# Reordering three instruction streams in a graph-attention layer: transposes ahead of the whole aggregate of the node tile before

## The chip, the cores and the metric

The kernel runs on one core of one Trainium2 chip. The metric is the device time of one execution in microseconds (us), as a median over runs. A core has five instruction streams that matter here: TensorE (PE in the profile, with its weight loads as PEld), VectorE (DVE), ScalarE (ACT), GpSimd (POOL) and SyncE (SP), the last two issuing transfers. Each stream runs its own instructions in the order in which the program wrote them, and a semaphore wait in a stream holds back all that stands behind it in that stream.

## The reference: one attention layer on a graph, a KAN feed-forward, a residual and a norm

```python
HW = h @ W
s = HW @ a[:OUT_F, 0];  t = HW @ a[OUT_F:, 0]
e = leaky_relu(s[row] + t[col], 0.2)
m = segment_max(e, row);  ex = exp(e - m[row])
den = segment_sum(ex, row)
agg = segment_sum((ex / den[row])[:, None] * h[col], row)
basis = b_splines(agg, grid)                       # 8 cubic splines per feature
out = silu(agg) @ base_w.T + einsum('nip,oip->no', basis, spline_w)
x = layernorm(x + out)
```

There are 1250 nodes with 512 features each and 21250 edges (`row` and `col` are `src` and `dst` with self loops). `W` is 512 x 512, `a` has 1024 values, `spline_w` is 512 x 512 x 8.

## The kernel before: a count matrix, then dense attention per tile of 128 nodes, then 36 units of matmuls

The graph is turned into dense work. Stage one (0 to about 76 us) builds with one-hot matmuls a count matrix `C` (how many edges run from each of the 1250 source nodes to each other node) and from it a mask `Z`. Meanwhile TensorE makes the two rows `s` and `t`.

Stage two is the one that the change touches. It handles ten tiles of 128 nodes, `j` = 0 to 9 (`NT` is 10). For each tile a chain of steps runs over three engines; each step is a small Python function that emits instructions and waits:

- `greatest(j)` (DVE, line 601) finds the largest `t` over the neighbours of each node; `small(j)` (lines 611 to 620) makes of it the two biases of the exponentials, in five tiny operations.
- `e1(j)` (ACT, line 818) and `e2(j)` (line 825) are two exponentials over 1250 columns. `e1` writes one of three buffers `ex[j % 3]` and waits for the transposes of tile j-3 and for `small(j)`. `e2` writes the one buffer `ex[3]`, so it waits until DVE has read it for tile j-1 (`s_top`).
- `weigh(j)` (DVE, lines 629 and 632) takes the larger of the two, multiplies by the counts and sums: unnormalised attention weights. `inverse(j)` (lines 641 to 645) makes the reciprocal of their sum.
- `turn(j)` (PE, line 1052) is ten transposes of the weights into PSUM; it waits for `weigh(j)` and for `p_low` of tile j-2, its last two blocks for `p_low` of tile j-1.
- `p_high(j)` (ACT, line 833) copies the transposed weights into a rounded 32-bit form `ph`, `p_low(j)` (DVE, line 652) makes the remainder `pl`. `p_low` waits for `p_high`, `p_high` for `turn`.
- `aggregate(j)` (PE, line 1069) is 30 matmuls of 512 columns in three groups of ten: `ph` with the high part of x, `pl` with the high part, `ph` with the low part. They accumulate into one of two PSUM banks; before group one of tile j it waits for `normalise(j-2)`.
- `normalise(j)` (ACT, line 842) multiplies the bank by the reciprocal into `yr`; `back(j)` (PE, line 1079) is four transposes of `yr`, behind `normalise(j)` and behind `evacuate(j-1)`; `evacuate(j)` (ACT, line 849) copies their result into `xt`, the input of stage three.

Tile 0 is cut in two pieces, (0, 0) and (0, 1), so that TensorE can begin early. The order of the steps on each engine is written out by hand, and that order alone decides which wait stands in front of which work.

Stage three (170 us to the end) has 36 units of 30 matmuls each (line 1113). For a unit `u`, `outer(u)` (ACT, lines 865 to 870), `spline(u)` (DVE, lines 695 to 701), `base_high(u)` (ACT, 882 and 884), `base_low(u)` (DVE, 708 and 711) make the moving input, and `low_weights(u)` (DVE, line 593) the low part of the weights, from two transfers: `wh` issued by POOL at line 374 when unit u-3 is done, and `wring` issued by SP at line 286. Units 0 and 1 have their weights long before; the transfers for unit 2 on wait for the last `aggregate`. The stage ends with a residual and a norm.

Of the kernel before, what the change touches and what calls it, by code (L numbers as in the profile page):

```python
# [10 lines left out]
NT = 10  # L11
# [40 lines left out]
def build(nc, x, xT, edges, dstN, WT, a2, baseT, splT, out):  # L52
    with ExitStack() as ctx:
# [165 lines left out]
        def smalls(j):  # L219

            return 5 * j
# [9 lines left out]
        def rows(w):  # L231
            return 128 if w < NT - 1 else LASTP
# [144 lines left out]
        def _(e):  # L377
# [218 lines left out]
            def greatest(j):  # L596
                if j == 0:
                    e.wait_ge(s_trow, 3)
                else:
                    e.wait_ge(s_tmax, j)  # L600
                e.tensor_tensor_reduce(out=scrap[:, 0:N], in0=trow[:, 0:N], in1=Z[:, j, 0:N], scale=1.0, scalar=-BIG,
                                       op0=ALU.subtract, op1=ALU.max, accum_out=tmax[:, j:j + 1]).then_inc(s_tmax, 1)

            def small(j):

                s, t = scol[:, j:j + 1], tmax[:, j:j + 1]
                y, m, r1, r2 = (sm[:, k, j:j + 1] for k in range(4))
                n = smalls(j)
                e.wait_ge(s_tmax, j + 1)
                e.wait_ge(s_scol, 1)  # L610
                e.scalar_tensor_tensor(out=t, in0=t, scalar=-BIG / 10, in1=t, op0=ALU.is_gt, op1=ALU.mult
                                       ).then_inc(s_small, 1)
                e.wait_ge(s_small, n + 1)
                e.tensor_tensor(y, s, t, ALU.add).then_inc(s_small, 1)
                e.wait_ge(s_small, n + 2)
                e.scalar_tensor_tensor(out=m, in0=y, scalar=SLOPE, in1=y, op0=ALU.mult, op1=ALU.max
                                       ).then_inc(s_small, 1)
                e.wait_ge(s_small, n + 3)
                e.tensor_tensor(r1, s, m, ALU.subtract).then_inc(s_small, 1)
                e.scalar_tensor_tensor(out=r2, in0=s, scalar=SLOPE, in1=m, op0=ALU.mult, op1=ALU.subtract  # L620
                                       ).then_inc(s_small, 1)

            def weigh(j, p=0):
                lo, hi = pieces(j)[p]
                b = ex[:, j % 3, lo:hi]
                n = upto(j, p)
                e.wait_ge(s_e1, n)
                e.wait_ge(s_e2, n)
                e.tensor_tensor(b, b, ex[:, 3, lo:hi], ALU.max).then_inc(s_top, 1)  # L629
                e.wait_ge(s_top, n)  # L630
                e.wait_ge(s_cnt, ND)
                e.scalar_tensor_tensor(out=b, in0=b, scalar=1.0, in1=C[:, j, lo:hi], op0=ALU.min, op1=ALU.mult,
                                       accum_out=den0[:, p:p + 1] if j == 0 else den[:, 0, j:j + 1]
                                       ).then_inc(s_p, 1)

            def inverse(j):

                d = den[:, 0, j:j + 1]
                e.wait_ge(s_p, j + 2)
                if j == 0:  # L640
                    e.tensor_scalar(d, den0[:, 0:1], den0[:, 1:2], 1e-30, ALU.add, ALU.max).then_inc(s_den, 1)
                else:
                    e.tensor_scalar(d, d, 1e-30, None, ALU.max).then_inc(s_den, 1)
                e.wait_ge(s_den, j + 1)
                e.reciprocal(den[:, 1, j:j + 1], d).then_inc(s_rden, 1)

            def p_low(j, p=0):
                a, b = blocks(j, p)
                e.wait_ge(s_phi, upto(j, p))
                if j >= 3:  # L650
                    e.wait_ge(s_agg, j - 2)
                e.tensor_tensor(pl[:, j % 3, a:b, :].rearrange("p k r -> p (k r)"), ps_t(j)[:, 128 * a:128 * b],  # L652
                                ph[:, j % 3, a:b, :].rearrange("p k r -> p (k r)").bitcast(F32), ALU.subtract
                                ).then_inc(s_plo, 1)
# [4 lines left out]
            small(1)  # L659
            weigh(0, 0)  # L660
            weigh(0, 1)
            inverse(0)
            p_low(0, 0)
            greatest(2)
            small(2)
            p_low(0, 1)
            weigh(1)
            inverse(1)
            weigh(2)
            inverse(2)  # L670
            p_low(1)
            greatest(3)
            small(3)
            greatest(4)
            small(4)
            for j in range(1, NT - 1):
                p_low(j + 1)
                if j + 2 < NT:
                    weigh(j + 2)
                    inverse(j + 2)  # L680
                if j + 4 < NT:
                    greatest(j + 4)
                    small(j + 4)
                if j in (6, 7):
                    low_weights(j - 6)


            def spline(u):
# [86 lines left out]
        def _(e):  # L775
# [37 lines left out]
            def e1(j, p=0):  # L813
                lo, hi = pieces(j)[p]
                if j >= 3:
                    e.wait_ge(s_t, upto(j - 3, len(pieces(j - 3)) - 1))
                e.wait_ge(s_small, smalls(j + 1) - 1)
                e.activation(ex[:, j % 3, lo:hi], trow[:, lo:hi], ACT.Exp, bias=sm[:, 2, j:j + 1]).then_inc(s_e1, 1)
# [53 lines left out]
            def base_high(u):  # L872
# [10 lines left out]
                else:  # L883
                    e.activation(parts(sh, u), bufs(u)[0], ACT.Relu).then_inc(s_shi, 1)  # L884

            def roots(w0, w1):
                p = rows(w1 - 1)
                a = sd[0:p, w0 % 5:w0 % 5 + w1 - w0]
                e.wait_ge(s_var, w1)
                e.activation(a, a, ACT.Sqrt).then_inc(s_root, 1)  # L890
# [6 lines left out]
                    e.activation(y, y, ACT.Identity, bias=nb[0:p, k:k + 1], scale=sd[0:p, k:k + 1]  # L897
                                 ).then_inc(s_fina, 1)

            for p in range(2):  # L900
                e1(0, p)
                e2(0, p)
            e1(1)
            p_high(0, 0)
            p_high(0, 1)
            e2(1)
            e1(2)
            e2(2)
            p_high(1)
            normalise(0)  # L910
            e1(3)
            e2(3)
            for j in range(1, NT - 1):
                if j == NT - 2:
                    outer(0)
                    base_high(0)
                p_high(j + 1)
                if j < NT - 2:
                    normalise(j)
                    evacuate(j - 1)  # L920
                if j + 3 < NT:
                    e1(j + 3)
                    e2(j + 3)
            e.wait_ge(s_setup, SETUP[f"bias{2 * NP}"])
            outer(1)
            normalise(NT - 2)
            evacuate(NT - 3)
            outer(2)
            base_high(1)
            normalise(NT - 1)  # L930
            evacuate(NT - 2)
# [16 lines left out]
        def _(e):  # L948
# [132 lines left out]

            turn(0, 0)
            turn(0, 1)
            for j in range(NT):
                aggregate(j, 0, 2)
                if j + 1 < NT:
                    turn(j + 1)
                aggregate(j, 2, 3)
                if j:
                    back(j - 1)  # L1090

            def operands(u):
                e.wait_ge(s_shi, u + 1)
# [78 lines left out]
```

## Time and profile before

| | us |
|---|---|
| median of 3 runs | 429.8 |
| the three runs | 430.31, 429.8, 429.67 |
| the profiled execution's own time | 430.31 |
| its span in the trace | 428.5 |
| busy time of PE, DVE, ACT | 399.4, 367.2, 274.0 |

The profile is of one execution. The span runs from the first to the last recorded instruction; 1.8 us of the execution's own time lie around it. Busy time of PE overstates its use, since matmuls are pipelined and their ends are modelled. In the slices of the page each digit is the busy share of a fortieth of the span (10.7 us) in tenths, and PEclk is the clock that TensorE was granted, in tenths of its full 2.4 GHz.

### The profile page before, as it was taken

How to read it: one execution, taken by the hardware profiler on the slowest of the kernel's cores; microseconds unless marked ns; L12 is line 12 of the kernel's file. 1: busy time of each engine (PE TensorE's matmuls, PEld its weight loads, DVE VectorE, ACT ScalarE, POOL GpSimd, SP SyncE). 2: the span in 40 equal slices, each digit the busy share in tenths (PEclk: the TensorE clock that was granted, in tenths of full speed). 3: DMA queues.
4: the chain of work that ended last, by engine and by line, in shares of the span. 5: the costliest groups of instructions: out<-in, count | busy, mean ns of one | idle time of the engine just before them, and what ended most of it. 6: DMA issues, size and time to landing. Idle time of an engine off the chain costs nothing.

```text
span 428.5 us, 5227 instructions
## 1 busy us (share of the span) xinstructions
PE 399.4 (93%) x1881; PEld 306.0 (71%) x1881; DVE 367.2 (86%) x457; ACT 274.0 (64%) x299; POOL 33.1 (8%) x162
## 2 busy tenths in 40 slices
PE   3999995299999999999999999999999999999994
PEld 0436563288888888878778888888777777777772
DVE  7968999997868867799988999989799969999645
ACT  7535675456456659788659586678646785779212
POOL 5100000100000000001100110101011010101000
PEclk9999999589999999999999999999999999999998
DMA  8980000600000000955454636363242346371303
GB/s 265 376 201 2 2 0 0 198 0 2 0 0 2 1 2 6 337 173 144 151 165 134 192 102 194 113 182 89 67 139 50 98 124 194 101 217 50 98 1 115
DMA packets 23452, 45.91 MB, mean 107 GB/s; under 512 B 1831, under 2 KB 2043, under 8 KB 23427
## 3 DMA queue, kind: packets, MB, share of 16 engines
q0 software_dynamic: 11088, 21.44, 18.6%
q1 hardware_dynamic: 12338, 24.14, 17.9%
q8 instruction: 15, 0.25, 0.2%
q14 instruction: 11, 0.08, 0.1%
HBM read 43.02 MB, written 2.56 MB: 106 GB/s over the span
## 4 chain that ended last, share of the span: by engine, by line
PE 54%; issue 29%; DVE 9%; POOL 3%; DMA 3%; ACT 0%; DVEq 0%; POOLq 0%
PE PS L1113 24%; PE PS L1069 17%; PE PS L1013 5%; POOL wh L374 3%; PE PS L1052 3%; DVE still L414 2%; DMA wh<-in_splT 2%; PE PS L989 2%; DVE oh L394 1%; DVE xl L502 1%; PE PS L968 1%; PE PS L1079 1%; DVE wl L593 1%; DMA ei<-in_edges 1%; DVE ex L629 0%
## 5 line engine op out<-in xcount | busy, mean ns | idle before, releaser
L1113 PE MATMUL PS<-wh,s 128*128 128x512 f32 (+1 forms) x720 | 225.2, 392 | 2.3 <-ACT s L884 1.1
L1113 PEld LDWEIGHTS PS<-wh,s 128*128 128x128 f32 (+1 forms) x720 | 133.4, 185 | 36.4 <-ACT s L884 3.5
L1113 PE MATMUL PS<-wl,s 128*128 128x512 f32 (+1 forms) x360 | 141.1, 392 | 0.0
L884 ACT ACTIVATE s<-v 128x1280 fp32r<-128x1280 f32 (+1 forms) x32 | 40.0, 1250 | 63.9 <-DVE v L701 58.9
L1113 PEld LDWEIGHTS PS<-wl,s 128*128 128x128 f32 (+1 forms) x360 | 66.8, 185 | 15.2
L1013 PE MATMUL PS<-oh,still 128*128 128x320 bf16 x304 | 45.4, 304 | 9.9 <-DVE still L414 7.9
L695 DVE SCALAR_TENSOR_TENSOR v<-v,v 128x1280 f32<-128x1280 f32 (+1 forms) x32 | 46.5, 1454 | 4.8 <-ACT v L870 4.8
L1013 PEld LDWEIGHTS PS<-oh,still 128*128 128x128 bf16 x304 | 28.8, 99 | 29.6 <-DVE still L414 9.6
L701 DVE SCALAR_TENSOR_TENSOR v<-v,v 128x1280 f32<-128x1280 f32 (+1 forms) x32 | 46.8, 1461 | 3.3
L711 DVE SCALAR_TENSOR_TENSOR s<-v,s 128x1280 fp32r<-128x1280 f32 (+1 forms) x32 | 46.5, 1454 | 0.6 <-ACT s L884 0.6
L697 DVE SCALAR_TENSOR_TENSOR v<-v,v 128x1280 f32<-128x1280 f32 (+1 forms) x32 | 46.5, 1454 | 0.0
L867 ACT ACTIVATE v<-xt,bias 128x1280 f32<-128x1280 f32 (+1 forms) x32 | 42.9, 1342 | 3.5 <-DVE s L711 2.1
L374 POOL DMA_DIRECT2D wh<-in_splT x32 | 22.8, 714 | 279.8 <-PE PS L1113 170.6
L870 ACT ACTIVATE v<-v,bias 128x1280 f32<-128x1280 f32 (+1 forms) x32 | 42.4, 1326 | 0.0
L868 ACT ACTIVATE v<-xt,bias 128x1280 f32<-128x1280 f32 (+1 forms) x32 | 42.4, 1325 | 0.0
L593 DVE TENSOR_TENSOR wl<-wring,wh 128x1024 fp32r<-128x1024 f32 x24 | 29.2, 1221 | 10.4 <-issue 10.4
L394 DVE TENSOR_TENSOR oh<-im,mk 128x2560 bf16<-128x2560 f16 x21 | 31.0, 1478 | 0.1
L414 DVE TENSOR_TENSOR still<-iq,qk 128x1024 bf16<-128x1024 uint16 (+1 forms) x40 | 25.4, 653 | 5.9 <-PE PS L1013 5.9
L792 ACT CAST C<-PS 128x320 uint16<-128x320 f32 x40 | 17.0, 425 | 20.1 <-PE PS L1013 19.5
L652 DVE TENSOR_TENSOR pl<-PS,ph 128x1280 fp32r<-128x1280 f32 (+2 forms) x11 | 15.1, 1368 | 14.7 <-ACT ph L833 14.7
L1069 PE MATMUL PS<-xh,ph 128*128 128x512 f32 x100 | 27.6, 425 | 0.0
L833 ACT CAST ph<-PS 128x1280 fp32r<-128x1280 f32 (+2 forms) x11 | 12.4, 1132 | 21.4 <-PE PS L1052 21.4
(125 smaller groups left out, 374.4 us busy)
## 6 DMA issues: line engine op xcount, KB each, us to landing
wh<-in_splT POOLq DMA_DIRECT2D x32, 512.0 KB, 4.5
wring<-in_splT SPq DMA_DIRECT2D x21, 512.0 KB, 4.4
xt<-in_xT SPq DMA_DIRECT2D x1, 2500.0 KB, 11.6
xn<-in_x SPq DMA_DIRECT2D x1, 2304.0 KB
xh<-in_x POOLq DMA_DIRECT2D x1, 2304.0 KB, 13.3
out<-xr SPq DMA_DIRECT2D x9, 256.0 KB
wh<-in_baseT POOLq DMA_DIRECT2D x4, 512.0 KB, 5.3
wring<-in_baseT SPq DMA_DIRECT2D x3, 512.0 KB, 4.1
```

The source lines that it names most:

```text
L374: e.dma_start(wh[u % NWS][:, :, :], w_source(u)).then_inc(s_wh[u % NWS], 16)
L695: e.scalar_tensor_tensor(out=ba, in0=bw, scalar=2.0, in1=ba, op0=ALU.subtract, op1=ALU.mult, reverse0=True).then_inc(s_a3, 1)
L697: e.scalar_tensor_tensor(out=bq, in0=bw, scalar=2.0, in1=bq, op0=ALU.subtract, op1=ALU.mult).then_inc(s_b3, 1)
L701: e.scalar_tensor_tensor(out=bw, in0=bq, scalar=2 / 3, in1=ba, op0=ALU.add, op1=ALU.min).then_inc(s_spl, 1)
L711: e.scalar_tensor_tensor(out=parts(sl, u), in0=bufs(u)[0], scalar=0.0, in1=parts(sh, u).bitcast(F32), op0=ALU.max, op1=ALU.subtract).then_ ...
L867: e.activation(bw, agg_in, ACT.Abs, bias=bias[:, q - 1:q], scale=2.5).then_inc(s_abs, 1)
L868: e.activation(bq, agg_in, ACT.Square, bias=bias[:, NP + q - 1:NP + q], scale=2.5 * sq2).then_inc(s_q2, 1)
L870: e.activation(ba, bw, ACT.Square, bias=bias[:, 2 * NP:2 * NP + 1], scale=-sq6).then_inc(s_a2, 1)
L884: e.activation(parts(sh, u), bufs(u)[0], ACT.Relu).then_inc(s_shi, 1)
L1013: m = e.matmul(PS[:, w % 6, 0:MV], still[:, w % RH, v, :], oh[:, (FIRST[w] + v) % (RB * TB), :], start=(v == 0), stop=(v == VIS[w] - 1))
L1069: m = e.matmul(PS[:, 5 + j % 2, :], pp[0:r, j % 3, place(j, t), :], xs[0:r, t, :], start=(i == 0 and t == 0), stop=(i == 2 and t == NT - 1))
L1113: m = e.matmul(PS[0:rows(w), w % 8, :], sx[:, ic, tl * 128:tl * 128 + rows(w)], wx[:, ic, :], start=first and n == 0, stop=last and n == 2)
```

## The change: where each step stands in three streams

No instruction is added or removed and no operand changes. On TensorE `turn(j)` stood between group two and group three of `aggregate(j-1)`, and `back(j-1)` behind `aggregate(j)`; from tile 3 on the order becomes `turn(j)`, `aggregate(j-1)` whole, `back(j-2)`. For tiles 0 to 2 `turn` stays between groups, and `back(0)` comes behind `aggregate(1)`, as before. On DVE `p_low`, `weigh`, `inverse`, `greatest` and `small` are put into another order, and so are `p_high`, `normalise`, `e1`, `e2` and `evacuate` on ACT; there `outer(2)` also moves ahead of `normalise(8)`.

```diff
 (DVE)
             weigh(0, 1)
-            inverse(0)
             p_low(0, 0)
+            p_low(0, 1)
+            weigh(1)
             greatest(2)
             small(2)
-            p_low(0, 1)
-            weigh(1)
+            p_low(1)
+            weigh(2)
+            inverse(0)
             inverse(1)
-            weigh(2)
-            inverse(2)
-            p_low(1)
             greatest(3)
             small(3)
+            p_low(2)
+            weigh(3)
             greatest(4)
             small(4)
-            for j in range(1, NT - 1):
-                p_low(j + 1)
-                if j + 2 < NT:
-                    weigh(j + 2)
-                    inverse(j + 2)
-                if j + 4 < NT:
-                    greatest(j + 4)
-                    small(j + 4)
-                if j in (6, 7):
-                    low_weights(j - 6)
+            for j in range(2, NT):
+                if j > 2:
+                    p_low(j)
+                    if j + 1 < NT:
+                        weigh(j + 1)
+                inverse(j)
+                if j + 3 < NT and j > 1:
+                    greatest(j + 3)
+                    small(j + 3)
+                if j in (7, 8):
+                    low_weights(j - 7)
 (ACT)
             e1(1)
             p_high(0, 0)
             p_high(0, 1)
             e2(1)
+            p_high(1)
             e1(2)
             e2(2)
-            p_high(1)
-            normalise(0)
             e1(3)
-            e2(3)
-            for j in range(1, NT - 1):
-                if j == NT - 2:
+            for j in range(2, NT):
+                if j == NT - 1:
                     outer(0)
                     base_high(0)
-                p_high(j + 1)
-                if j < NT - 2:
-                    normalise(j)
-                    evacuate(j - 1)
-                if j + 3 < NT:
-                    e1(j + 3)
-                    e2(j + 3)
+                p_high(j)
+                normalise(j - 2)
+                if j + 1 < NT:
+                    e2(j + 1)
+                if j + 2 < NT:
+                    e1(j + 2)
+                if j >= 3:
+                    evacuate(j - 3)
             outer(1)
+            outer(2)
             normalise(NT - 2)
             evacuate(NT - 3)
-            outer(2)
             base_high(1)
 (TensorE)
             turn(0, 0)
             turn(0, 1)
-            for j in range(NT):
-                aggregate(j, 0, 2)
-                if j + 1 < NT:
-                    turn(j + 1)
-                aggregate(j, 2, 3)
-                if j:
-                    back(j - 1)
+            aggregate(0, 0, 2)
+            turn(1)
+            aggregate(0, 2, 3)
+            aggregate(1, 0, 2)
+            turn(2)
+            aggregate(1, 2, 3)
+            back(0)
+            for j in range(3, NT + 1):
+                if j < NT:
+                    turn(j)
+                aggregate(j - 1)
+                back(j - 2)
```

## Rows read from the trace of the kernel before

**Rows 1.** The page: PE by slices; chain of waits, stage two (start, us, what).

```profile
PE   3999995299999999999999999999999999999994
...
103.57 0.44 PE PS L1079 x4
...
108.62 1.09 PE PS L1052 x10
...
112.03 0.44 PE PS L1079 x4
...
163.23 6.91 PE PS L1069 x30
```

**Rows 2.** Timeline, the start of stage two (start, us, engine, line, operation).

```profile
74.51 0.30 PE L1037 MATMUL PS<-one_moving,one_still 128*128 128x320 bf16 x1 [2.64 <-DVE one_still L571]
...
83.98 1.14 PEld L1052 LDWEIGHTS PS<-ident,ex 128*128 128x128 f32 x6 [1.10 <-DVE ex L632]
83.99 1.54 PE L1052 MATMUL PS<-ident,ex 128*128 128x128 f32 x6 [0.70 <-DVE ex L632]
...
85.18 4.61 PE L1069 MATMUL PS<-xh,ph 128*128 128x512 f32 x10
...
87.97 1.45 DVE L629 TENSOR_TENSOR ex<-ex 128x1250 f32<-128x1250 f32 x1
...
90.85 0.08 DVE L632 DVE_READ_ACCUMULATOR ex<-ex,C 128x1 f32 x1
...
91.23 1.46 DVE L629 TENSOR_TENSOR ex<-ex 128x1250 f32<-128x1250 f32 x1
...
92.01 1.26 PE L1052 MATMUL PS<-ident,ex 128*128 128x128 f32 x10
...
93.30 1.23 ACT L833 CAST ph<-PS 128x1280 fp32r<-128x1280 f32 x1 [2.50 <-PE PS L1052]
...
94.56 1.49 DVE L652 TENSOR_TENSOR pl<-PS,ph 128x1280 fp32r<-128x1280 f32 x1
...
95.97 1.45 DVE L601 CUSTOM_DVE_ANT_0 scrap<-trow,Z 128x1250 bf16<-128x1250 f32 x1
...
98.30 1.34 ACT L818 ACTIVATE ex<-trow,sm 128x1250 f32<-128x1250 f32 x1 [2.00 <-DVE sm L620]
99.55 1.32 ACT L825 ACTIVATE ex<-trow,sm 128x1250 f32<-128x1250 f32 x1
...
103.61 0.69 ACT L842 ACTIVATE yr<-PS,den 128x512 f32<-128x512 f32 x1 [1.09 <-PE PS L1069]
...
104.19 0.58 ACT L849 COPY xt<-PS 128x512 f32<-128x512 f32 x1
```

**Rows 3.** Windows (busy of each engine, then granted clock), where the clock fell and rose.

```profile
76.00:77.00 1.00, 0.00 (x0) 0.00 (x0) 0.76 (x1) 0.00 (x0) 0.00 (x0) 0.61 0.00 0
...
89.50:90.00 0.50, 0.50 (x3) 0.37 (x2) 0.50 (x1) 0.50 (x1) 0.00 (x0) 0.62 0.00 0
```

**Rows 4.** Timeline, end of stage two and unit 2 (waits in brackets).

```profile
161.64 1.37 ACT L867 ACTIVATE v<-xt,bias 128x1280 f32<-128x1280 f32 x1
...
176.06 1.35 ACT L867 ACTIVATE v<-xt,bias 128x1280 f32<-128x1280 f32 x1
...
185.72 0.47 PE L1113 MATMUL PS<-wh,s 128*128 128x512 f32 x1 [1.04 <-DVE wl L593]
```

**Rows 5.** Timeline of PE alone, 206 to 262 us: the one wait.

```profile
221.34 0.47 PE L1113 MATMUL PS<-wh,s 128*128 128x512 f32 x1 [0.86 <-ACT s L884]
```

**Rows 6.** Timeline of POOL, stage three: issues of `wh`.

```profile
193.09 0.71 POOL L374 DMA_DIRECT2D wh<-in_splT  x1 [7.39 <-PE PS L1113]
200.00 0.71 POOL L374 DMA_DIRECT2D wh<-in_splT  x1 [6.20 <-PE PS L1113]
...
228.73 0.71 POOL L374 DMA_DIRECT2D wh<-in_splT  x1 [7.23 <-PE PS L1113]
235.53 0.71 POOL L374 DMA_DIRECT2D wh<-in_splT  x1 [6.09 <-PE PS L1113]
```

## The prediction on record

> **What bounds the kernel now.** I read the page first and looked where TensorE has no hole: its line of slices shows 9 from 84 us on, apart from the last slice [rows 1]. Then the chain of waits: in stage two it consists of TensorE's pieces alone, end to end. One tile takes 112.47 - 104.01 = 8.46 us there (ends of two `back`): 1.09 for `turn`, 6.91 for the 30 matmuls of `aggregate`, 0.44 for `back`, sum 8.44. The last `aggregate` ends at 170.14 [rows 1]. So no reordering can win anything between 84 and 170 us; it can only open holes there. Any gain must lie after 170 us, where two waits of PE are shown: 1.04 us before unit 2, on `low_weights` [rows 4], and 0.86 us before unit 7, on `base_high` [rows 5]. Last I read the timeline of the start of stage two, for the duration of each step and what follows it on its engine [rows 2].
>
> **Prices of the steps** [rows 2]. `weigh`: 87.97 to 90.93, 2.96. `inverse`: 90.93 to 91.23, 0.30. From the start of `greatest` to the start of the `e1` that needs it: 98.30 - 95.97 = 2.33. `e1` to the next ACT step 1.25, which is 0.09 less than its duration of 1.34; `e2` ends 1.33 after its start. I take `p_high` at 1.23 - 0.09 = 1.14, `normalise` 104.19 - 103.61 = 0.58. A released engine starts 0.03 after its releaser (93.27 to 93.30, 94.53 to 94.56).
>
> **The change, part by part.** Instructions and transfers are the same in number; only their places move, so the sum is made of waits alone.
>
> *Tiles 0 and 1, no price.* `turn(0)` and the first two groups of `aggregate(0)` keep their times. `weigh(1)` is now behind `p_low(0, 1)` but ahead of `greatest(2)`, and it started at 87.97 before; it can only be a little earlier, and `turn(1)` starts at 92.01 as before.
>
> *Tiles 2 and 3, where holes open.* `greatest(2)` and `small(2)` used to run before `weigh(1)`; now they follow it, and `e1(2)` stands behind `p_high(1)`. Reckoned from there: `p_high(1)` 93.30, `e1(2)` 94.44, `e2(2)` 95.69 to 97.02, `weigh(2)` 97.05 to 100.01. `turn(2)` is due at 100.00, so it is met by a hair. But behind `weigh(2)` stand two `inverse` (0.60) and only then `greatest(3)`, at 100.65; it releases `e1(3)` at 102.98. And `e1(3)` stands at the head of ACT: queued behind it are `p_high(2)` (104.23), `normalise(0)` (105.37 to 106.06), `e2(3)` (105.95 to 107.28). TensorE reaches `back(0)` at 103.57 [rows 1] and waits for `normalise(0)` until 106.09: hole one, 2.5 us. It does `back(0)` and then stands before `turn(3)`, for which DVE must first do `weigh(3)`: 107.31 to 110.27. `turn(3)` starts at 110.31: hole two, 3.8 us. Behind that wait stand all further matmuls. Before, `back(0)` had ended at 104.01 and other work followed at once; the rest of the stage is the same work in another order. The loss is 110.31 - 104.01 = 6.3 us.
>
> *Tile 4, and the clock.* `greatest(4)` starts only after `weigh(3)`, at 110.3, so the same chain runs again: `e1(4)` 112.64, `p_high(3)` 113.89, `normalise(1)` 115.03, `e2(4)` 115.61 to 116.94, `weigh(4)` until 119.93. With `turn(3)`, `aggregate(2)` and `back(1)` at full speed TensorE would come to `turn(4)` at 110.31 + 8.44 = 118.75: hole three, 1.2 us. But the clock will have fallen. The granted clock dropped to half within 76 to 77 us (a mean of 0.61 is 0.78 us low, so at 76.2), while TensorE had done nothing since 74.82 [rows 2, 3]: 1.4 us. Hole one alone is longer. It rose again within 89.5 to 90 us (0.62: at 89.9), 5.9 us after unbroken work had begun at 83.99 [rows 2, 3]. At the low clock six transposes took 85.18 - 83.99 = 1.19, so ten 1.98 against 1.09; ten matmuls took 4.61, 0.461 each, against 6.91 / 30 = 0.230 at the full clock [rows 1]. So of 5.9 us, 1.98 is `turn(3)` (0.9 lost), and 3.9 is 8.5 matmuls, each 0.231 longer: 2.0 lost. Sum 2.9. This contains hole three, since TensorE then comes to `turn(4)` at 121.6, after 119.9; it is not added. Bounds: 1.2 if the clock never drops, and 3.2 if it stays low for 4.7 us from the first matmul on (as from 85.18 to 89.9), behind the ten slow transposes: 0.9 + 10.2 x 0.231.
>
> *Tiles 5 to 9, no price, with this cover.* From the start of `turn(j)`: end 1.26, `p_high` at 1.29, `normalise` 2.43, `e2(j+1)` 3.01 to 4.34, `weigh(j+1)` 4.37 to 7.33. `turn(j+1)` is due at 8.44, so 1.1 us of slack; were it gone, each of five tiles would pay. `back(j-2)` finds its `normalise` and `evacuate` done some 2 us ahead. `e1` no longer blocks, as its `small` is a tile ahead. Moving `turn` out from between groups saves 0.02 a tile, nothing.
>
> A place to weigh the notes. Behind the wait that ends at 83.98 the weight load and the transposes start within 0.01 us of each other, so no load was made ahead during the wait; the restarts above are priced so [rows 2]. The Trainium skill, "TensorE: Matmul & The Clock Gate", in the section "Architectural detail: the array is 16× 32×32, not 1× 128×128", says that TensorE's queue can pull weight loads ahead of matmuls in flight; if that worked past a semaphore wait, each hole would be one weight load shorter: by the row's 1.14 us for six, 0.4 us over both at the low clock, and the sum that much smaller, inside the bounds.
>
> *After the last `aggregate`: a gain.* Call its end E. Counted back from E by one `aggregate`, one `back`, one `aggregate` and one `turn` (15.35), `turn(9)` now starts at E - 15.4; `p_high(9)` (1.29 later), `normalise(7)` (1.14) and `evacuate(6)` (0.58, then 0.5) follow and `outer(1)` starts at E - 11.9. Before, it started at 161.64, E - 8.5 [rows 4]: 3.4 us earlier. `outer(3)`, at 176.06 before, should keep this lead, as `outer(2)` is moved up too, and with it `spline(3)` and the `low_weights` on which unit 2 waited. Unit 2, due when its predecessor ends, then does not wait: gain 1.04. After it, units took 200.00 - 193.09 = 6.91 against 6.80 at 228.73 to 235.53 [rows 6], because DVE and ACT, not TensorE, set their pace; with 3 us of lead four such units go at TensorE's pace: 0.4 to 0.5. The 0.86 before unit 7 I leave standing, since its `low_weights` sits behind a transfer that TensorE's own progress releases; it may go too. Gain 1.5, bounds 1.0 and 2.4. Stage three is otherwise the same work.
>
> **Sum.** 6.3 + 2.9 - 1.5 = +7.7 us. In its own frame the profiled execution would go from 430.31 (span 428.5 and 1.8 around it) to 438.0; from the median of 429.8 I get 437.5.
>
> **Rivals.**
> 1. *The clock holds through the holes.* Then hole three is paid instead: 6.3 + 1.2 - 1.5 = +6.0, 435.8. For: 0.44 us of transposes stand between the holes. Against: it fell after 1.4 idle us [rows 2, 3].
> 2. *The clock comes back late*, and `turn(3)` and the whole of `aggregate(2)` run low: 0.9 + 30 x 0.231 = 7.8 in place of 2.9, +12.6, 442.4. For: the rise was seen only once. Against: that once it came within ten matmuls.
> 3. *The later tiles have no slack.* If `weigh(j+1)` ended 1.7 us later than reckoned (PSUM reads of ACT and DVE lengthened by each other), five tiles pay 0.6 each: +10.7, 440.5. Against: durations in the loop hardly vary.
> 4. *Faster.* ACT is not held at `e1(3)`: if `small(3)` were done by about 96.7, everything behind it would be 6.3 us sooner, no hole opens, the clock stays up, and only the tail's gain is left: -1.5 to -2, 428.2. For: TensorE has no wait at all there before. Against: `greatest(3)` cannot start before `weigh(2)`, which needs `e2(2)`, which stands behind `p_high(1)` at 93.30; it would take a chain of 6 us to vanish.
> 5. *Nothing to be seen*: half of the loss is not there and the tail pays the rest back. No row speaks for it.
>
> **Numbers.** My forecast 0.76, rival 1 0.09, rival 2 0.05, rival 3 0.05, rival 4 0.03, rival 5 0.02. The forecast's own range: low 6.3 + 1.2 - 2.4 = +5.1, high 6.3 + 3.2 - 1.0 = +8.5, and 0.3 to 1 us on either side for the links of a chain of nine steps: 434.6 to 439.2. It takes in rival 1 and not rivals 2 and 3. Within 0.2% (0.9 us) counts as the same, which is about what a measurement can tell: faster 0.03, same 0.02, slower 0.95.
>
> **What would show it.** In the changed trace: PE idle 2.5 us before line 1079's first group, released by `normalise`, and 3.8 us before the fourth `turn`, released by line 632; ACT idle before the fourth long `e1`, released by `small`, about 5 us after its `e2(2)`; a granted clock of 0.5 from within hole one until about 116 us, and no other; ten transposes of about 2 us; periods of 8.44 from tile 5 on with no PE wait; no wait of PE before unit 2. The prediction is wrong if `back(0)` doesn't wait, if holes recur after tile 4, or if the tail doesn't start its `outer(1)` some 3 us earlier against the last `aggregate`.

## The result: 437.8 us against 430.0, and the profile after

| | before | after |
|---|---|---|
| median, 4 runs each | 430.02 us (429.67 to 430.31) | 437.76 us (437.09 to 438.13) |
| ratio, 95% interval | | 1.0178 (1.0153 to 1.0203) |
| profiled execution, own time / span | 430.31 / 428.5 us | 438.15 / 436.4 us |

The total came out where it was forecast (437.5). It did so with one term of the sum far off, the gain in the tail, and with misses the other way that made up for it, so the trace has to be read by pieces. First the page: PE's slices and the clock. Before, PE had 9 from 84 us on [rows 1].

```profile
PE   3999994395999999999999999999999999999994
...
PEclk9999999599799999999999999999999999999998
```

The digit 5 in PE's slice 10 (98 to 109 us) is the new idle time, and the 7 in PEclk behind it (109 to 120 us) is the clock's fall. Both lie in stage two. Rows picked from the timeline of the changed kernel, from tile 0 to tile 5, have columns of start, duration, engine, line, operation, and in brackets idle time and its releaser. `turn` is now line 1055, `aggregate` 1072, `back` 1082, `e1` 820, `e2` 827, `p_high` 835, `normalise` 844.

```profile
84.69 1.54 PE L1055 MATMUL PS<-ident,ex 128*128 128x128 f32 x6 [0.70 <-DVE ex L632]
85.89 3.45 PE L1072 MATMUL PS<-xh,ph 128*128 128x512 f32 x10
91.47 1.28 PE L1055 MATMUL PS<-ident,ex 128*128 128x128 f32 x10
92.79 1.23 ACT L835 CAST ph<-PS 128x1280 fp32r<-128x1280 f32 x1 [4.48 <-PE PS L1055]
102.36 1.34 ACT L820 ACTIVATE ex<-trow,sm 128x1250 f32<-128x1250 f32 x1 [5.88 <-DVE sm L620]
103.61 1.21 ACT L835 CAST ph<-PS 128x1280 fp32r<-128x1280 f32 x1
104.71 0.69 ACT L844 ACTIVATE yr<-PS,den 128x512 f32<-128x512 f32 x1
105.29 1.33 ACT L827 ACTIVATE ex<-trow,sm 128x1250 f32<-128x1250 f32 x1
105.45 0.66 PE L1082 MATMUL PS<-ident,yr 128*128 128x128 f32 x4 [2.24 <-ACT yr L844]
106.73 1.46 DVE L629 TENSOR_TENSOR ex<-ex 128x1250 f32<-128x1250 f32 x1 [0.39 <-ACT ex L827]
109.75 2.00 PEld L1055 LDWEIGHTS PS<-ident,ex 128*128 128x128 f32 x10 [3.88 <-DVE ex L632]
109.75 2.40 PE L1055 MATMUL PS<-ident,ex 128*128 128x128 f32 x10 [3.64 <-DVE ex L632]
111.80 4.10 PE L1072 MATMUL PS<-xh,ph 128*128 128x512 f32 x10
120.80 1.25 PE L1055 MATMUL PS<-ident,ex 128*128 128x128 f32 x10
129.23 1.25 PE L1055 MATMUL PS<-ident,ex 128*128 128x128 f32 x10
```

Read from the bottom of the chain upwards. TensorE stood 2.24 us before `back(0)`, for `normalise(0)`. That began at 104.71, right behind `p_high(2)` at 103.61, and this right behind `e1(3)` at 102.36, which had kept ACT idle for 5.88 us for `small(3)` (DVE, line 620). Then TensorE stood 3.64 us before `turn(3)`, for `weigh(3)`, which began at 106.73 when `e2(3)` was done. From tile 4 on the starts of `turn` are 8.43 apart (120.80, 129.23, 137.66) and no PE row has a bracket.

Windows over the clock (busy time of each engine in turn, then the granted clock):

```profile
87.50:88.00 0.50, 0.50 (x3) 0.39 (x2) 0.50 (x1) 0.50 (x1) 0.00 (x0) 0.66 0.00 0
107.00:108.00 1.00, 0.00 (x0) 0.00 (x0) 1.00 (x1) 0.00 (x0) 0.00 (x0) 1.00 0.00 0
108.00:108.50 0.50, 0.00 (x0) 0.00 (x0) 0.47 (x2) 0.00 (x0) 0.00 (x0) 0.82 0.00 0
115.00:115.50 0.50, 0.50 (x4) 0.42 (x2) 0.50 (x1) 0.50 (x1) 0.00 (x0) 0.85 0.00 0
```

It was full until 108.3, 2.2 us after `back(0)` had ended, and so fell in the second hole, not in the first. It was full again at 115.15, 5.4 us after `turn(3)` began. At the start of the stage it rose at about 87.84, 3.15 us after the first unbroken work (84.69), where before it took 5.9 [rows 3].

Stage three: picked rows of `low_weights` for units 2 and 3 (DVE), the issues of `wh` (POOL), and PE's only waits from 178 to 323 us.

```profile
188.96 1.22 DVE L593 TENSOR_TENSOR wl<-wring,wh 128x1024 fp32r<-128x1024 f32 x1
193.42 1.23 DVE L593 TENSOR_TENSOR wl<-wring,wh 128x1024 fp32r<-128x1024 f32 x1 [3.24 <-issue]
185.99 0.72 POOL L374 DMA_DIRECT2D wh<-in_splT  x1 [6.58 <-PE PS L1121]
193.27 0.72 POOL L374 DMA_DIRECT2D wh<-in_splT  x1 [6.57 <-PE PS L1121]
200.07 0.72 POOL L374 DMA_DIRECT2D wh<-in_splT  x1 [6.08 <-PE PS L1121]
207.92 0.72 POOL L374 DMA_DIRECT2D wh<-in_splT  x1 [7.13 <-PE PS L1121]
200.55 0.47 PE L1121 MATMUL PS<-wh,s 128*128 128x512 f32 x1 [0.78 <-ACT s L886]
229.11 0.47 PE L1121 MATMUL PS<-wh,s 128*128 128x512 f32 x1 [0.68 <-ACT s L886]
```

The wait before unit 2 [rows 4] is gone, as forecast. But 0.78 us stand before unit 3 instead, and the one of 0.86 [rows 5] has an answer of 0.68. What lies behind is in the row at 193.42: DVE stood 3.24 us with `low_weights(3)` at its head. This one needs the transfer issued at 185.99, when unit 0 was done, and ended its wait 7.4 us after that issue. DVE had its lead up to here and lost it in this row of this execution; experiment 5 shows below that it does not lose it in each.

**Where the time went, by pieces of the two traces.** Up to `turn(0,1)`: 84.69 against 83.99, +0.70; this arises in stage one, which the change doesn't touch: at about 11 us a group of 7 matmuls took 2.05 us instead of 1.40, and all that follows is later by it. In the traces below `turn(0,1)` starts at 83.70 to 84.20 with the old orders of DVE and ACT, and at 84.25 to 84.87 with the new ones. From `turn(0,1)` to the end of the last `aggregate` (178.39; 170.14 before [rows 1]): 93.70 against 86.15, +7.55. From there to the end of the span: 258.01 against 258.36, -0.35. Sum +7.9.

### The profile page after: what moved, and what is told of

Same layout as the page of the kernel before. It is cut to its first block, busy times and chain, and to the rows that moved or that the text cites. A ratio compares the mean times of both kernels' runs of the same rounds, so it can differ in the third digit from the quotient of the medians.

```text
span 436.4 us, 5227 instructions
## 1 busy us (share of the span) xinstructions
PE 401.7 (92%) x1881; PEld 307.5 (70%) x1881; DVE 367.6 (84%) x457; ACT 273.0 (63%) x299; POOL 33.2 (8%) x162
## 3 DMA queue, kind: packets, MB, share of 16 engines
HBM read 43.02 MB, written 2.56 MB: 104 GB/s over the span
## 4 chain that ended last, share of the span: by engine, by line
issue 54%; PE 30%; DVE 8%; POOL 4%; DMA 3%; ACT 0%; DVEq 0%; POOLq 0%
PE PS L1121 21%; PE PS L1016 5%; POOL wh L374 4%; DMA wh<-in_splT 2%; DVE still L414 2%; PE PS L992 2%; DVE oh L394 1%; DVE xl L502 1%; PE PS L971 1%; DMA ei<-in_edges 1%; DVE wl L593 1%; DVE v L703 0%; DVE st L725 0%; DVE v L699 0%; DVE v L697 0%
## 6 DMA issues: line engine op xcount, KB each, us to landing
out<-xr SPq DMA_DIRECT2D x9, 256.0 KB
```

## The experiments

In all kernels below the three waits of DVE's loop over leftover edges (`s_ovp`, `s_ova`, `s_ovz`) are on the constant 1 instead of `n + 1`, which is the same for this graph. "Control" is the first of them. The lines in the diffs are those of the changed kernel, or of the kernel before where said. Each kernel was timed beside runs of the kernel before on the same chip.

**1. Control: the changed kernel with those waits alone.**

> The changed kernel, with one thing altered that all kernels of these experiments share: in the loop for edges that the fixed windows miss, DVE waits on the constant 1 instead of the pass number, which is the same for this graph, where the loop runs once. Both theories expect the time of the changed kernel, 437.8 us, within 0.5. It is what the others are compared with.

Measured 438.19 us, ratio 1.0168 (1.0136 to 1.0199). The trace repeats that of the changed kernel: `back(0)` waits 2.23, `turn(3)` 3.64, `turn(3)` to `turn(4)` is 11.03, and the clock rose early here too. So the two holes are no accident of one execution, and both theories' time holds.

**2. TensorE's new order alone, DVE and ACT as before.**

```diff
-            for j in range(NT):            (all of before's PE loop)
+            aggregate(0, 0, 2)
+            turn(1)
+            ...
+            for j in range(3, NT + 1):     (turn(j), aggregate(j - 1), back(j - 2))
```

> The kernel before, with TensorE's order of the changed kernel and the orders of DVE and ACT of before. Theory A (each order asks for its own lead, and the holes come from TensorE wanting turn(3) right behind back(0) as well as from the late chain on ACT and DVE): back(0) does not wait, since normalise(0) is early in this order; turn(3) waits for weigh(3), which by the durations of before is ready at 107.0 against 104.0 when TensorE comes: one hole of 3.0 us, none later, and up to 2.6 more if the clock falls in it: 433 with the clock up, 435.5 with it down. Rival B (TensorE's order is innocent, all comes from DVE and ACT): no hole, 430 or a little less.

Measured 435.64, ratio 1.0131 (1.0106 to 1.0157). PE rows with a bracket in stage two:

```profile
107.06 2.40 PE L1052 MATMUL PS<-ident,ex 128*128 128x128 f32 x10 [2.96 <-DVE ex L632]
126.08 1.31 PE L1052 MATMUL PS<-ident,ex 128*128 128x128 f32 x10 [0.37 <-DVE ex L632]
143.52 1.31 PE L1052 MATMUL PS<-ident,ex 128*128 128x128 f32 x10 [0.37 <-DVE ex L632]
160.94 1.31 PE L1052 MATMUL PS<-ident,ex 128*128 128x128 f32 x10 [0.35 <-DVE ex L632]
```

This is theory A, in its time as well (435.5 with the clock down). Hole one is not there, so it belongs to the orders of DVE and ACT. Hole two is there with 2.96 us and belongs to TensorE's: `turn(3)` now stands ahead of the whole of `aggregate(2)` and is wanted 4.6 us sooner. From `turn(1)` (92.10) to `turn(3)` are 14.96 us here and 18.28 in the changed kernel, so the orders of DVE and ACT make `weigh(3)` another 3.3 us later there; hole one has taken most of that before hole two begins. What neither theory had were three waits of 0.35 to 0.37, one every second tile: DVE's old order has too little slack for TensorE's new one.

**3. The new orders of DVE and ACT, TensorE as before.**

```diff
-            for j in range(3, NT + 1):     (all of after's PE loop)
+            for j in range(NT):
+                aggregate(j, 0, 2)
+                ...                        (turn(j + 1), group three, back(j - 1))
```

> The changed kernel with TensorE's order of before. Theory A: hole one stays (back(0) waits for normalise(0), about 2.2 us), but then the first two groups of aggregate(2), 4.6 us, stand before turn(3) and cover the wait for weigh(3), so hole two is gone, the clock stays up, and tile 4 has its cover too: about 432.2. Rival B (the orders of DVE and ACT alone make both holes): 437 or more.

Measured 455.54, ratio 1.0581 (1.0556 to 1.0606), 23 us above theory A. Hole one is there (2.24 us) and hole two isn't, as theory A had it; rival B had both, so its "437 or more" holds without its reason. The loss is elsewhere, and neither had it. Two ACT rows and then three PE rows of the trace:

```profile
114.26 0.69 ACT L844 ACTIVATE yr<-PS,den 128x512 f32<-128x512 f32 x1
...
117.29 0.58 ACT L851 COPY xt<-PS 128x512 f32<-128x512 f32 x1
...
118.01 0.71 PE L1082 MATMUL PS<-ident,yr 128*128 128x128 f32 x4 [3.92 <-ACT xt L851]
...
130.84 0.63 PE L1082 MATMUL PS<-ident,yr 128*128 128x128 f32 x4 [2.60 <-ACT xt L851]
...
143.67 0.63 PE L1082 MATMUL PS<-ident,yr 128*128 128x128 f32 x4 [2.64 <-ACT xt L851]
```

ACT's new order puts `evacuate(j-3)` at the end of what stands behind `p_high(j)`, which waits for `turn(j)`. TensorE's old order wants that `evacuate` before its next `back`. The view of waits gives 17.0 us in eight such waits, and the clock fell three times, at 118.4, 132.1 and 156.0, each time behind such a hole with TensorE at work again (0.69 over 120 to 123 us). One part alone costs 5.3 us, the other 25, both together 7.7. The costs don't add up, since an order of one engine is right or wrong only against the others'.

**4. The changed kernel with `e1(3)` behind `normalise(0)`.**

```diff
             e2(2)
-            e1(3)
             for j in range(2, NT):
                 ...
                 normalise(j - 2)
+                if j == 2:
+                    e1(3)
                 if j + 1 < NT:
                     e2(j + 1)
```

> The changed kernel with one step moved: e1(3) stands behind p_high(2) and normalise(0) on ACT, not ahead of them. Theory A: hole one (2.2 us) goes, since normalise(0) runs at 102.1 to 102.7, ahead of the 103.6 at which TensorE comes; but e2(3) is only 1.3 us earlier, so weigh(3) and turn(3) are only 1.3 us earlier and hole two grows to about 4.5: 1.35 less than the changed kernel, 436.4. Rival B (the holes add, and taking away one takes away its whole length): 2.2 less, 435.5.

Measured 435.25, ratio 1.0111 (1.0085 to 1.0138), 2.9 us under the control.

```profile
103.02 0.60 PE L1083 MATMUL PS<-ident,yr 128*128 128x128 f32 x4
108.29 2.40 PE L1056 MATMUL PS<-ident,ex 128*128 128x128 f32 x10 [4.68 <-DVE ex L632]
110.34 3.14 PE L1073 MATMUL PS<-xh,ph 128*128 128x512 f32 x10
```

`back(0)` doesn't wait, and `turn(3)` still does, now 4.68. From `turn(0,1)` to `turn(3)` are 23.64 us against 25.15 in the control: 1.5 sooner. So of the 2.24 us of hole one only 1.5 were a loss of its own; the rest would have been waited in hole two anyway, for `weigh(3)`. Another 1.0 us is the clock: with one longer hole instead of two it came back at about 111.6, 3.3 us after `turn(3)` began (5.4 in the changed kernel), the first group took 3.14 instead of 4.10, and `turn(3)` to `turn(4)` 10.04 instead of 11.03. The stretch after the last `aggregate` was 0.6 us shorter too (257.7 against 258.3 in the control), which this edit doesn't touch. By the time alone, rival B would have been right; the trace shows A's hole with another clock.

**5. The changed kernel with 14 matmuls of filler before `turn(3)`.**

```diff
+            e.wait_ge(s_plo, upto(1))
+            for k in range(14):
+                e.matmul(PS[:, 3, :], ph[:, 1, 0, :], xh[:, 0, :], start=True, stop=True)
             for j in range(3, NT + 1):
```

> The changed kernel with 14 extra matmuls of 512 columns on TensorE between back(0) and turn(3), into PSUM columns that turn(3) or later transposes overwrite; their results are not used. They last 3.2 us, inside hole two of 3.64 us, so they delay nothing. Theory A (the low clock costs 2.6 us after hole two, but 1.1 us of it covers a third wait, of turn(4) for weigh(4), which is ready at 119.3 in the trace of the changed kernel, while TensorE at full clock would come at 118.2): turn(3) and aggregate(2) run at the full clock, a wait of about 1.1 us appears before turn(4), and the time is 1.4 us less: 436.4. Rival B (no third wait): 2.6 less, 435.2. Rival C (the clock does not matter to the end): 437.8.

Measured 436.37, ratio 1.0181 (1.0143 to 1.0219), which can't be told from the control's 1.0168. That the time is theory A's says nothing: the kernel before ran at 429.33 beside it, and at 430.36 beside the control.

```profile
106.77 5.05 PE L1096 MATMUL PS<-xh,ph 128*128 128x512 f32 x14
111.66 1.25 PE L1055 MATMUL PS<-ident,ex 128*128 128x128 f32 x10
...
120.24 1.31 PE L1055 MATMUL PS<-ident,ex 128*128 128x128 f32 x10
...
185.48 0.71 POOL L374 DMA_DIRECT2D wh<-in_splT  x1 [6.58 <-PE PS L1124]
...
191.77 1.23 DVE L593 TENSOR_TENSOR wl<-wring,wh 128x1024 fp32r<-128x1024 f32 x1 [2.10 <-issue]
```

The clock fell here while the filler ran (0.85 over 107 to 107.5), behind hole one, and came back at about 110.8. The filler therefore took 5.05 us, not 3.2, and made `turn(3)` about 1.0 late; but then one tile took 8.58 instead of 11.05, and theory A's wait before `turn(4)` isn't there. That leaves a gain of 1.5 us in these rows. The stage as a whole doesn't show it (93.63 us from `turn(0,1)` to the end of the last `aggregate`, 93.70 in the changed kernel), since at its start the clock rose late here and cost 1.35 up to `back(0)`. The run also shows that the clock can fall behind a hole of 2.2 us: the second one isn't needed.

The last two rows bear on the tail, in which nothing differs from the changed kernel. `low_weights(3)` ran 6.3 us after the issue of its transfer and not 7.4, TensorE didn't wait before unit 3 or anywhere up to 323 us, and from the last `aggregate` to the end are 256.0 us, 2.0 less than in the changed kernel.

**6. The changed kernel with the residual's rows moved to unit 8.** `residual_rows(0)` is a transfer of 1.28 MB, issued by SP at the end of stage two.

```diff
-            residual_rows(0)
             for u in range(1, NU + 1):
+                if u == 8:
+                    residual_rows(0)
```

> The changed kernel with one transfer moved on SP: the 1.28 MB of rows for the residual are fetched in unit 8's turn and not right behind the last aggregate, where they share the engines with the weights of units 2 to 4. Theory A (the lead of ACT and DVE at the end of stage two was lost because low_weights(3) waited 3.2 us for its weights, which took 7.4 us to land behind that transfer): they land in about 5, the wait of TensorE before unit 3 (0.78 in its record, 1.05 by the spacing of the units) goes: 1.0 less, 436.8. Rival B (the landing time is not a matter of that transfer, or DVE's own pace sets unit 3): no difference, 437.8.

Measured 436.23, ratio 1.0173 (1.0139 to 1.0208): the ratio doesn't tell theory A from rival B. The trace says more:

```profile
189.03 2.42 DVE L594 TENSOR_TENSOR wl<-wring,wh 128x1024 fp32r<-128x1024 f32 x2
...
193.33 0.72 POOL L375 DMA_DIRECT2D wh<-in_splT  x1 [6.57 <-PE PS L1122]
200.13 0.72 POOL L375 DMA_DIRECT2D wh<-in_splT  x1 [6.08 <-PE PS L1122]
206.93 0.72 POOL L375 DMA_DIRECT2D wh<-in_splT  x1 [6.08 <-PE PS L1122]
```

`low_weights(3)` follows `low_weights(2)` with no wait, so the transfer issued at 186.05 had landed by 190.2, at most 4.2 us after its issue and not 7.4. Units are 6.80 apart, PE has no wait until 323 us, and the part after the last `aggregate` takes 255.6 us, 2.5 less than in the changed kernel. So the lead is there, and it is lost or kept by when this transfer lands. With the rows in their old place it took 7.4, 7.3, 7.3 and 6.3 us until DVE could go on (changed kernel, experiments 1, 4, 5), with the rows late at most 4.2 and 4.3 (here and in experiment 12): the rows slow it. But the lead was lost in the first three alone, with 258.0, 258.3 and 257.7 us after the last `aggregate`, and in experiment 5, with the rows in place, a landing 1.1 us earlier brought nearly as much as moving them did. What moving them is worth in the median execution, these traces, one each, don't show.

**7. The kernel before with `low_weights(2)` ahead of `spline(3)`.** This is the gain that the change makes in the tail, without its orders in stage two.

```diff
+            low_weights(2)
             spline(3)
-            low_weights(2)
             low_weights(3)
```

> The kernel before with one step moved on DVE: low_weights(2) ahead of spline(3), where DVE stood idle for 2.3 us waiting for ACT. Theory A: the 1.04 us before unit 2 goes, and nothing else is later: 1.0 to 1.4 less than before, 428.7. Rival B (the weights of unit 2 have not landed by 177.7, so DVE waits for them with spline(3) behind, and the wait moves to unit 3 as in the changed kernel): no gain, 429.8.

Measured 429.68, ratio 1.0009 (0.9987 to 1.0031): no difference, as rival B had it; DVE waited 1.21 us for the weights of unit 2. The 1.04 before unit 2 went, 0.22 came before unit 3, and the wait before a later unit grew from 0.86 to 1.48 (220.52). A wait was moved, and no pace was changed.

**8. The kernel before with that, the rows of the residual late, and 46 short matmuls ahead of stage two**, so that the clock is up when the stage starts.

```diff
+            for k in range(46):
+                e.matmul(PS[:, 6, 0:MV], still[:, 0, 0, :], oh[:, 0, :], start=True, stop=True)
             turn(0, 0)
             turn(0, 1)
```

> The kernel before with three edits: low_weights(2) ahead of spline(3), the residual rows fetched in unit 8's turn, and 46 small matmuls (320 columns, results unused, into a PSUM bank that the first write of aggregate(1) overwrites) in the 7.35 us in which TensorE is idle ahead of stage two, so that its clock does not fall. Theory A: turn(0) and aggregate(0) run at the full clock, and turn(1) starts about 1.0 us earlier, where weigh(1) takes over as the bound; with 1.0 to 1.5 from the end of the stage the sum is 2.0 to 2.5 less than before: 427.6. Rival B (the matmuls delay turn(0, 0) or the bound is weigh(1) from the start): no more than the other two edits give, 428.6.

Measured 427.9, ratio 0.997 (0.9948 to 0.9993), so it beats the kernel before by 1.3 us, with an interval that just excludes no difference. That is nearer to the 1.2 of rival B than to theory A's 2.0 to 2.5, though the profiled execution has theory A's 1.0 in the stage: 85.18 us from `turn(0,1)` to the end of the last `aggregate`, before 86.15. The edits of experiments 6 and 7 are in this kernel too, and the diff leaves them out.

```profile
82.41 0.60 PE L1053 MATMUL PS<-ident,ex 128*128 128x128 f32 x4
83.72 0.87 PE L1053 MATMUL PS<-ident,ex 128*128 128x128 f32 x6 [0.71 <-DVE ex L633]
84.35 2.80 PE L1070 MATMUL PS<-xh,ph 128*128 128x512 f32 x10
86.98 2.52 PE L1070 MATMUL PS<-xh,pl 128*128 128x512 f32 x10
90.72 1.31 PE L1053 MATMUL PS<-ident,ex 128*128 128x128 f32 x10 [1.22 <-DVE ex L633]
```

Transposes and the first group ran at full speed (2.80 against 4.61 [rows 2]), and 1.22 us of that were lost at once before `turn(1)`, where `weigh(1)` was late.

**9. The kernel before with the residual's rows late, alone.** The diff is that of experiment 6.

> The kernel before with only the residual rows' transfer moved to unit 8's turn. Theory A (the transfer is half of the tail's cost: with ACT and DVE as late as in this order the 1.04 us before unit 2 stays, as spline(3) stands before low_weights(2), but the later wait before unit 7 and part of the slow units go): 0.5 to 1.3 less than before. Rival B (the transfer is all of it): 2 or more less. Rival C (nothing without the lead): no difference.

Measured 429.47, ratio 1.0004 (0.9981 to 1.0027). The 0.86 before unit 7 is gone, 1.04 before unit 2 stays, and 0.59 and 0.28 came at 275.50 and 331.30. Taken alone it is worth nothing that these runs can tell: rival C.

**10. The same with 40 short matmuls.**

> The kernel before with the residual rows' transfer moved and 40 small matmuls (results unused) on TensorE ahead of stage two. Theory A: the filler ends before weigh(0, 0) and the clock is up when stage two begins; turn(1) then waits for weigh(1), 7.0 us after turn(0, 1) instead of 8.0: 1.0 less than the kernel with the transfer moved alone. Rival B (the clock's rise falls where it falls by chance, and in half of the executions stage two begins as fast without the filler): 0.5 less.

Measured 430.03, ratio 1.0021 (0.9989 to 1.0053); no gain of either theory is shown. In the profiled execution the filler ran at full clock, and so was over at 80.7. The clock was then 0.84 over 82 to 84 us and 0.50 over 84 to 85, and the first group took 4.62. A filler counted in matmuls is shorter when the clock is up, and then ends too early.

**11. Candidate two: 40 matmuls, and `outer(2)` moved up beside the edits of experiment 8.**

```diff
             outer(1)
+            outer(2)
             normalise(NT - 2)
             evacuate(NT - 3)
-            outer(2)
```

> The kernel before with four edits: the transfer moved, 40 matmuls of filler, low_weights(2) ahead of spline(3), and outer(2) ahead of normalise(8) on ACT, as the change has it. Theory A: with the lead of outer(2) (1.2 us) and no wait before unit 2, the stage from the last aggregate on has no wait up to unit 18, as in the changed kernel with the transfer moved, 2.4 us less there; with 1.0 from the clock: 3 less than before. Rival B (outer(2) ahead of normalise(8) delays back(8), which stands behind the last aggregate): the gain of 0.6 or more is lost again.

Measured 428.47, ratio 0.9968 (0.9951 to 0.9986). That is 1.4 us less than before, where theory A had 3, and it can't be told from experiment 8. The filler of 40 took 7.27 here, with the clock low from about 75.5 to 78.6 us, and ended at 81.9.

**12. The changed kernel with 10 filler matmuls and the residual's rows late.**

> The changed kernel with both single edits together, since each alone is about as large as what a few runs can tell: 10 matmuls of filler (350 ns each in the earlier trace, so 3.5 us, results unused) between back(0) and turn(3), and the residual rows' transfer in unit 8's turn. Theory A (the low clock behind hole two costs 1.4 net of the third wait, and the transfer 2.4 from the last aggregate on): 3.8 less than the changed kernel, a ratio to the kernel before of about 1.009, and a record with no wait of TensorE in units 0 to 18. Rival B (what the two traces showed was chance, as the timed ratios of the two single edits, 1.0181 and 1.0173, would have it): the ratio stays at 1.017.

Measured 434.89, ratio 1.0116 (1.0095 to 1.0137): between theory A (1.009) and rival B (1.017), with both outside the interval.

```profile
105.81 2.56 PE L1097 MATMUL PS<-xh,ph 128*128 128x512 f32 x10
109.70 1.31 PE L1056 MATMUL PS<-ident,ex 128*128 128x128 f32 x10 [1.33 <-DVE ex L633]
...
119.29 1.31 PE L1056 MATMUL PS<-ident,ex 128*128 128x128 f32 x10 [0.66 <-DVE ex L633]
...
103.00:118.00 15.00, 11.34 (x55) 8.82 (x55) 12.00 (x23) 9.55 (x10) 0.00 (x0) 1.00 0.00 0
```

This is stage two with the clock's fall taken out: 1.00 throughout (last row, a window of 15 us). `turn(3)` is not made late by the filler, 25.06 us after `turn(0,1)` against 25.06 in the changed kernel. `turn(3)` to `turn(4)` is 9.59 instead of 11.05, and a third wait of 0.66 shows before `turn(4)`. So the fall is worth 1.46 us net of the wait that it hides, where the prediction had 2.9 - 1.2 = 1.7. After the last `aggregate` (176.96) come 256.1 us, 1.9 less than in the changed kernel. The ratio lies 0.0052 to 0.0062 under those of the changed kernel and the control, some 2.4 us, less than the 3.4 of the two pieces in the trace.

## Why the prediction was right, and where it was wrong

1. *Where the bound lies* (TensorE alone from 84 to 170 us, so a reordering can only open holes there). Right. Both holes opened in that stretch.
2. *Hole one, 2.5 us, on `normalise(0)` behind `e1(3)` behind `small(3)`.* Right: 2.24, same releasers. From `p_high(1)` to `back(0)` 12.66 us against the 12.79 reckoned over eight links. Experiment 4 removed it by moving `e1(3)` alone.
3. *Hole two, 3.8 us, on `weigh(3)`.* Right: 3.64. From `p_high(1)` to `turn(3)` 16.96 against 17.01.
4. *The clock falls within hole one.* Wrong: it held through it and `back(0)`, and fell at 108.3, in hole two. The step took "idle 1.4 us and it falls" from one row [rows 3]. But ahead of those 1.4 us stood one matmul of 0.30 us and, before it, an idle time of 2.64 [rows 2]; in the changed kernel it was 2.24 idle, 0.66 of work and again 2.2 idle before the fall. Hole one alone did not settle it: in experiments 5 and 12, with the same hole and filler behind it, the clock fell in the first (107.15) and not in the second. The time hung on when it came back, and that was 5.4 us after `turn(3)` began against 5.9 reckoned. Measured cost: `turn(3)` to `turn(4)` 11.05 against 8.44, so 2.6 for the 2.9 of the sum. Rival 1 would have been 1.2 there. With the clock held through both holes (experiment 12) rival 1's third wait appeared, with 0.66 us on a tile of 9.59, so 1.15 above 8.44: the reckoned hole three.
5. *Tiles 5 to 9 free, with 1.1 us of slack.* Right: 8.43 a tile and no wait. Experiment 2 shows that this slack comes from DVE's and ACT's new orders: without them every second tile waits 0.35 to 0.37.
6. *No weight load is made ahead during a semaphore wait.* The changed trace repeats the row: load and transposes of `turn(3)` both start at 109.75. But neither row can test it. In `PS<-ident,ex` the loaded operand is the second one, `ex`, and that is what `weigh(3)` has just made; loaded earlier, it would be unfinished. By the Trainium skill, "TensorE: Matmul & The Clock Gate", section "Architectural detail: the array is 16× 32×32, not 1× 128×128", TensorE's queue can pull weight loads ahead of matmuls in flight. Where the operand is ready the trace of the kernel before agrees: the loads of `back(0)` start at 103.18, while the matmuls before it (from 101.01, for 2.56 us) still run. The price without a load made ahead was right, for another reason than the one given.
7. *The tail gives back 1.5 us.* This step failed: the trace has 0.35. Its first half held: `outer(1)` starts 12.0 us before the last `aggregate` ends (11.9 reckoned), `low_weights(2)` ran 10.6 us after that end instead of 14.2, and unit 2 doesn't wait. What failed is the sentence that the lead would go on from there. It missed what `low_weights(3)` needs: a transfer released when TensorE ends unit 0, 7.6 us after the last `aggregate` in either kernel. With 7.4 us until DVE could go on, `low_weights(3)` ran at 15.03 after that end, before at 15.4, and the units behind it took 6.92 to 6.96 us as before. I had seen this kind of tie for unit 7 and left its wait standing for it, but not looked for it at unit 3. Experiments 6 and 12 show it: with the transfer of 1.28 MB out of the way, the weights are there and so are lead and pace. How much the step was off is less sure, as the landing time varies: with the same tail the gain against the 258.36 us of before is 0.35 here, 0.1 in the control, 0.7 in experiment 4 and 2.3 in experiment 5. Experiment 7 shows the other half, that removing the wait before unit 2 by itself brings nothing.
8. *What made up for it.* The forecast of +9.2 for the stage came out at +7.55. Of that difference, 1.24 is the clock's early rise at the start of the stage: `turn(1)` came 6.78 us after `turn(0,1)`, before 8.02; another 0.3 is the low clock of step 4. TensorE has the same instructions up to there, and in experiment 5, with the orders of the changed kernel, the clock rose late and `back(0)` came 22.11 us after `turn(0,1)`; the forecast had 22.10. So no link of the sum stands behind this 1.24, and that it made the total right is luck. Against it stands the +0.70 of stage one. The sum of +7.9 in spans is thus +7.7 by misses of opposite sign: 1.15 too much gain in the tail, 1.65 too much loss in the stage, and 0.70 that no step had.

Whether the early rise goes with the kernel in some way stays open. It was early in the profiled executions of the changed kernel, of experiments 1, 3, 4, 6 and 12, and late in those of before and of 2, 5, 7, 9 and 10; each is one execution. That is six of the seven kernels with the new orders of DVE and ACT, and none of five with the old ones (experiments 8 and 11, where filler had the clock up, are left out). It goes with stage one as well: `turn(0,1)` starts at 84.64 to 84.87 in the six early ones and at 83.70 to 84.25 in the six late ones. So the +0.70 and the 1.24 may be one effect of the kernel and not two chances; no run here separates them.

## What to carry to other kernels

An order of one engine's stream can only be judged against the others': work out, for each step that is moved up, what stands behind it when it waits, up to the first tile in which everything runs in its period, since the price lies in the ramp and not in the loop. A lead in time is worth something only up to the next instruction whose release hangs on the bounding engine itself (here a transfer released by the end of a unit): follow it to that point before booking a gain. And an idle stretch of TensorE costs its length and can cost a second time by the clock behind it: 2.6 us here on 5.9 idle, of which 1.5 were a loss beyond the wait that it hid (experiment 12).

## What the hardware did that I had not expected

- At the start of stage two, in the same TensorE code, the clock rose 3.0 to 3.3 us after `turn(0,1)` in six profiled executions and 5.3 to 6.0 us after it in six others. `turn(1)` came 6.7 to 6.9 us after `turn(0,1)` in the first and 7.8 to 8.2 in the second.
- After a hole it came back 3.3 us (experiment 4), 3.4 us (experiment 2, 107.06 to about 110.4) or 5.4 us (changed kernel and control) after TensorE's first work.
- The clock can fall while TensorE is at work again behind a hole (experiment 3, three times) and while filler is running: in experiment 5 within 107 to 107.5 us, in experiment 8 it was 0.76 over 75 to 76 us and 0.53 over 78 to 79 with TensorE busy all the time. The same 40 short matmuls took 5.60 us in experiment 10 and 7.27 in experiment 11.
- 512 KB of weights took 6.3 to 7.4 us until DVE could use them beside 1.28 MB of residual rows and the ring's transfers (four traces), and at most 4.2 and 4.3 without the rows (experiments 6 and 12).
